# Two 8-head graph-attention layers: projection and attention in one block, f1 and f2 as 16 more columns of W, and the last rows of the last layer settled head by head

## The chip, the cores and the metric

One core of one Trainium2 chip (of eight; the other seven are idle). The metric is the time on the device of one execution in microseconds, lower is better. The core's engines are TensorE (PE in the rows), VectorE (DVE), ScalarE (ACT), GpSimd (POOL) and SyncE (SP), which here only starts transfers. Engines run side by side, each through its own instructions in order, and wait for each other at semaphores.

## The reference

Four layers over N = 3327 nodes with 512 features and one adjacency matrix, each followed by a residual and a layer norm. Layers 2 and 3 are the ones that change:

```python
Wh = einsum('ni,hio->hno', x, W)              # 8 heads of 64 columns
f1 = einsum('hno,ho->hn', Wh, a1); f2 = einsum('hno,ho->hn', Wh, a2)
e = leaky_relu(f1[:, :, None] + f2[:, None, :], 0.2)
attention = softmax(where(adj[None] > 0, e, -9e15), axis=-1)
h_prime = einsum('hnm,hmo->hno', attention, Wh)
x = layernorm(x + elu(h_prime))               # layer 3: the same without elu
```

Layer 0 is a mean over neighbours with two dense products, layer 1 the same attention with one head of 512 columns.

## The kernel before, in words

Nodes are padded to 26 tiles of 128 rows (`T`, `P`). Everything is one core's program, in stages that end in a barrier of all engines (`end_stage`): the fold of layer 0's weights, its aggregation, and then for each attention layer `project` and `attend`. A name in a row begins with its stage: L2p_ is the projection of layer 2, L2a_ its attention.

**`project`**. For each tile t: SP loads 128 rows of y (two buffers: the load of tile t waits for the normalise of tile t-2), ACT normalises them to x (`normalise`, two tiles ahead of the product), stores x and, later, h. PE turns x by four transposes, ACT rounds the transposed tile to `xT_high`, DVE makes the rest `xT_low`, and PE makes h = x W as 12 products of 512 columns (high times high, high times low part of W, low times high; four chunks of 128 each). ACT copies h out of the accumulator; GpSimd adds it to `h_sum` (for the mean of h). In the 8-head layers DVE then makes f1 and f2 of the tile: two multiplications of 512 columns by a1 and a2 and two reductions over each head's 64. After the last tile DVE takes the maximum of f2, GpSimd's `partition_all_reduce` spreads it over the partitions (`f2_max`), b, u and R are made from it (ACT takes the exponentials), PE multiplies `h_sum` by 1/N for `mean_h` and turns f1, which goes to DRAM (`r_scratch`) so that it can be read back as rows. SP loads the first part of the mask behind the last y tile.

**`attend_heads`**. The target rows are cut into four groups of 7, 7, 6 and 6 tiles, and the work into 32 units (group, head): groups 0 and 1 alternate over the heads (units 0 to 15), then group 2 and group 3 run through all heads. A unit is 13 pairs of source tiles. For each pair ACT makes the sign of f1 + f2 (`sign`), DVE turns it with the mask into two one-byte masks (`below`, `above`, ring of 8 pairs), and PE multiplies these with `parts`: three bf16 pieces of the head's values times b and u, 3 x 65 columns, two products per source tile and target tile. `parts` of head 0 are cut in three `PIECES` of 4, 10 and 12 tiles before and during unit 0 (ten DVE steps each), the others behind earlier units. When a unit is done DVE sums its accumulators (`evacuate`), weighs and combines them into `sums`. Finished rows are divided, get the mean for empty rows and the residual, are normalised and stored tile by tile, one small step per pair from unit 16 on (`finish_step`, ten steps per tile, `SPREAD` 10); the six tiles of group 3 only after unit 31.

**`attend_one_head`** (layer 1, rows L1a_) works in 13 chunks of two target tiles. SP loads a chunk's `R` and mask one chunk ahead (two buffers); the first chunk also loads and cuts h of all 26 tiles. For each source tile DVE makes `weights` from R and mask, ACT `w_high`, DVE `w_low`, and PE 12 products of 256 and 258 columns.

**The queues.** SP's transfers, in its program order, go into one queue (q1 of the page), ACT's stores into another (q10). An SP wait in the middle of its program holds back everything that stands behind it.

## Time and profile before

| | us |
|---|---|
| three runs | 3454.65, 3455.49, 3456.73 (median 3455.49) |
| the profiled execution: its time, its span | 3458.3, 3456.5 |
| TensorE busy in the span | 3225.9 |
| layer 2: first product of the projection to first of attention | 1266.8 to 1379.7 |
| layer 3: the same | 2360.2 to 2473.9 |
| last product to the end | 3416.3 to 3456.5 |

Spans are us from the span's start. A busy TensorE is not TensorE at its peak; its products are pipelined, so the time from one to the next says more than the length of one.

### The profile page before, as it was taken

The page shows a single profiled execution, that of the slowest core. Times are in us where ns is not written, and L with a number is a line of the kernel's source. Part 1 is how long each engine was busy: PE and PEld are TensorE (multiplying, and loading weights), DVE is VectorE, ACT ScalarE, POOL GpSimd, SP SyncE. Part 2 cuts the span into 40 slices and gives each one's busy share as a digit, 9 for nine tenths or more (in the row PEclk, how much of TensorE's full clock was granted, in tenths as well). Part 3 has the DMA queues.
Part 4 walks back from the last instruction along what each step waited for, and adds up shares of the span by engine and source line. Part 5 has one row for each costly group of instructions (what it writes and reads, how often), then busy time and mean ns, then how long its engine had stood idle before and what let it go on. Part 6 is the DMA issues. An engine that isn't in the chain of part 4 may idle for free. (4 is left out here: it accounts for less than half of the span.)

```text
span 3456.5 us, 78143 instructions
## 1 busy us (share of the span) xinstructions
PE 3225.9 (93%) x29919; PEld 3012.8 (87%) x29919; DVE 2504.0 (72%) x5155; ACT 2028.4 (59%) x2727; POOL 240.9 (7%) x329
## 2 busy tenths in 40 slices
PE   7999999869999977999999999987699999999995
PEld 4777777759999965999999999985599999999995
DVE  3444443867777768988886777778898887677886
ACT  3222222433333344877877888864587887788782
POOL 1222221300000013000000000003100000000000
PEclk9999999989999988999999999998899999999997
DMA  5444433732211147312213433427622221433341
GB/s 183 131 132 126 133 123 98 233 116 63 64 50 50 53 119 237 100 57 67 87 58 147 154 130 133 153 71 210 205 62 58 87 67 66 187 131 130 133 154 51
DMA packets 183991, 398.52 MB, mean 115 GB/s; under 512 B 77451, under 2 KB 79557, under 8 KB 177599
## 3 DMA queue, kind: packets, MB, share of 16 engines
q1 hardware_dynamic: 152591, 340.18, 30.5%
q10 hardware_dynamic: 31152, 54.81, 4.2%
q8 instruction: 183, 3.00, 0.3%
q14 instruction: 65, 0.53, 0.0%
HBM read 273.95 MB, written 120.99 MB: 114 GB/s over the span
## 5 line engine op out<-in xcount | busy, mean ns | idle before, releaser
L1542 PE MATMUL L3a_acc<-L3a_parts,L3a_above 128*128 128x195 bf16 x5408 | 937.7, 248 | 18.9 <-DVE L3a_above L1316 18.9
L1542 PE MATMUL L2a_acc<-L2a_parts,L2a_above 128*128 128x195 bf16 x5408 | 937.0, 248 | 18.0 <-DVE L2a_above L1316 18.0
L1544 PE MATMUL L3a_acc<-L3a_parts,L3a_below 128*128 128x195 bf16 x5408 | 937.7, 249 | 0.0
L1544 PE MATMUL L2a_acc<-L2a_parts,L2a_below 128*128 128x195 bf16 x5408 | 937.0, 249 | 0.0
L1277 ACT ACTIVATE L2a_sign<-L2a_f_row,L_f 128x896 int8<-128x896 f32 (+1 forms) x832 | 748.5, 976 | 168.9 <-DVE L2a_below L1309 160.2
L1277 ACT ACTIVATE L3a_sign<-L3a_f_row,L_f 128x896 int8<-128x896 f32 (+1 forms) x832 | 747.2, 976 | 151.9 <-DVE L3a_below L1309 143.4
L1542 PEld LDWEIGHTS L3a_acc<-L3a_parts,L3a_above 128*128 128x128 fp8e4 x5408 | 533.1, 99 | 20.1 <-issue 19.8
L1542 PEld LDWEIGHTS L2a_acc<-L2a_parts,L2a_above 128*128 128x128 fp8e4 x5408 | 532.8, 99 | 19.1 <-issue 19.0
L1544 PEld LDWEIGHTS L3a_acc<-L3a_parts,L3a_below 128*128 128x128 fp8e4 x5408 | 527.7, 98 | 0.3
L1544 PEld LDWEIGHTS L2a_acc<-L2a_parts,L2a_below 128*128 128x128 fp8e4 x5408 | 527.5, 98 | 0.2
L418 ACT ACTIVATE ag_maskT<-ag_pT 128x384 fp32r<-128x384 bf16 (+1 forms) x234 | 112.4, 480 | 401.5 <-PE ag_pT L459 385.2
L944 ACT ACTIVATE L1a_w_high<-L1a_weights 128x256 fp32r<-128x256 f32 x338 | 140.8, 417 | 303.9 <-PE L1a_acc L1002 284.2
L1309 DVE TENSOR_TENSOR L2a_below<-L2a_sign,mask 128x448 int32<-128x448 int32 (+1 forms) x416 | 242.7, 584 | 69.6 <-PE L2a_acc L1544 66.0
L500 PE MATMUL ag_pA<-x_high,ag_maskT 128*128 128x512 f32 x676 | 287.0, 425 | 0.2 <-ACT ag_maskT L418 0.2
L1309 DVE TENSOR_TENSOR L3a_below<-L3a_sign,mask 128x448 int32<-128x448 int32 (+1 forms) x416 | 242.8, 584 | 54.2 <-PE L3a_acc L1544 52.9
L500 PE MATMUL ag_pA<-x_low,ag_maskT 128*128 128x512 f32 x676 | 267.8, 396 | 0.0
L1316 DVE TENSOR_TENSOR L3a_above<-L3a_below,mask 128x448 int32<-128x448 int32 (+1 forms) x416 | 242.3, 584 | 0.0
L1316 DVE TENSOR_TENSOR L2a_above<-L2a_below,mask 128x448 int32<-128x448 int32 (+1 forms) x416 | 242.0, 584 | 0.0
L1000 PE MATMUL L1a_acc<-L1a_V_high,L1a_w_high 128*128 128x256 f32 x676 | 193.7, 287 | 22.6 <-ACT L1a_w_high L944 22.3
L1037 DVE TENSOR_TENSOR L1a_w_low<-L1a_weights,L1a_w_high 128x256 fp32r<-128x256 f32 x338 | 143.7, 425 | 80.1 <-ACT L1a_w_high L944 78.3
L1325 DVE TENSOR_REDUCE L2a_halves<-L2a_acc 128x130 f32<-128x390 f32 x208 | 112.0, 559 | 122.3 <-PE L2a_acc L1544 121.9
L1325 DVE TENSOR_REDUCE L3a_halves<-L3a_acc 128x130 f32<-128x390 f32 x208 | 111.6, 559 | 119.1 <-PE L3a_acc L1544 118.6
(270 smaller groups left out, 5008.7 us busy)
## 6 DMA issues: line engine op xcount, KB each, us to landing
L2a_parts<-parts_scratch SPq DMA_DIRECT2D x16, 2535.0 KB, 9.6
L3a_parts<-parts_scratch SPq DMA_DIRECT2D x16, 2535.0 KB, 9.7
ag_adj<-in_adj SPq DMA_DIRECT2D x50, 576.0 KB, 3.8
parts_scratch<-L2a_parts SPq DMA_DIRECT2D x8, 2535.0 KB, 10.1
parts_scratch<-L3a_parts SPq DMA_DIRECT2D x8, 2535.0 KB, 10.4
ag_adj<-in_adj SPq DMA_DIRECT2D x25, 511.5 KB, 5.7
mask<-mask_scratch SPq DMA_DIRECT2D x4, 2912.0 KB, 13.7
mask_scratch<-ag_bytes SPq DMA_DIRECT2D x26, 416.0 KB, 6.0
```

Source lines behind the costliest of these rows:

```text
L418: nc.scalar.activation(maskT[:, c % RING, 0:k].rearrange("p c i -> p (c i)"), pT[:, c % RING, 0:k * P], ACT.Copy, scale=MARK).then_inc(mas ...
L500: last = nc.tensor.matmul(pA[:, p], maskT[:, c % RING, k], values[:, j], start=j == 0 and part == 0, stop=j == T - 1 and part == 1)
L944: nc.scalar.activation(w_high[:, j % 2], weights[:, j % 2], ACT.Copy).then_inc(high_ready, 1)
L1000: nc.tensor.matmul(acc[:, cp, i, 0, 0:HALF], w, values[:, j, 0:HALF], start=starts, stop=ends)
L1037: v.tensor_tensor(w_low[:, j % 2], weights[:, j % 2], w_high[:, j % 2].bitcast(F32), ALU.subtract).then_inc(low_ready, 1)
L1277: nc.scalar.activation(sign[:, at % S_RING, i, 0:cnt * P // 4].bitcast(I8), f1_row[:, n % 2, 0:cnt * P], ACT.Sign, bias=m.f2[:, h, j:j + 1 ...
L1309: v.tensor_tensor(tiles(below[:, at % W_RING], cnt), tiles(sign[:, at % S_RING], cnt), neighbours(g, jp), ALU.bitwise_and).then_inc(below_ ...
L1316: v.tensor_tensor(tiles(above[:, at % W_RING], cnt), tiles(below[:, at % W_RING], cnt), neighbours(g, jp), ALU.bitwise_xor).then_inc(above ...
L1325: v.tensor_reduce(halves[:, i], both.rearrange("p s (q e) -> p s e q", q=3), AX, ALU.add).then_inc(evacuated, 1)
L1542: nc.tensor.matmul(acc[:, tile % 8, 0:COLS], high[:, at % W_RING, j % 2, i * P:(i + 1) * P], parts[:, h % 2, j, 0], start=j == 0, stop=False)
L1544: last = nc.tensor.matmul(acc[:, tile % 8, 256:256 + COLS], low[:, at % W_RING, j % 2, i * P:(i + 1) * P], parts[:, h % 2, j, 1], start=Fa ...
```

## The change

- `project` and `attend_one_head` serve layer 1 alone. Behind its loads of h, SP now also loads W and a1, a2 of **both** 8-head layers, and GpSimd folds them into `W_ext` while attention of layer 1 runs: per layer and vector four multiplications of 128x512, five halving additions and one more (40 instructions in all).
- Layers 2 and 3 are one block each (`heads_layer`): no barrier between projection and attention. W has two halves of 264 columns (256 of W, 8 of `W_ext`), so a tile takes 24 products of 264 columns, and f1 and f2 come out of the accumulator by two small copies (`keep_f`). The products of tile 0 wait for W chunk by chunk.
- The signs and masks of the first four pairs are made during the last eight tiles. SP loads the first mask behind y tile 6, and behind y tile 18 it waits for f1 of the first 14 tiles, stores these and loads the first two rows of f1. PE's h_sum product is replaced by a second `partition_all_reduce`, of 128x512.
- `finish_step` starts a tile every 8 pairs in the last layer. Its six last tiles no longer wait: the mean and the residual are added beforehand (`load_late`, `add_late_mean`), each head is added when its unit is done (`settle`), and `close_late` takes the layer norm of all six at once, half of it on ACT.

```diff
@@ attend_one_head, SP and GpSimd @@
             each_tile(sp, load_h)
+            for n, layer in enumerate(eight):
+                for c in range(C):
+                    sp.dma_start(heads(next_W[:, n, c]), layer["W"][c * P:(c + 1) * P]).then_inc(next_here[n], 16)
+                for k in range(2):
+                    sp.dma_start(heads(next_a[:, n, k]), layer[("a1", "a2")[k]].partition_broadcast(P))\
+                      .then_inc(next_here[n], 16)
             sp.wait_ge(v_ready, T + 2)
             later_chunks(sp, chunk)
+        @block.gpsimd
+            for n in range(2):
+                pool.wait_ge(next_here[n], 16 * (C + 2))
+                for k in range(2):
+                    for c in range(C):
+                        own.link(nc.gpsimd.tensor_tensor(prod[:, c], next_W[:, n, c], next_a[:, n, k], ALU.mult))
+                    for w in (32, 16, 8, 4, 2):
+                        add(lanes[:, :, 0:w], lanes[:, :, 0:w], lanes[:, :, w:2 * w])
+                    add(m.W_ext[:, n, :, :, k * 4:k * 4 + 4], by_half[:, :, :, :, 0], by_half[:, :, :, :, 1])
@@ heads_layer, SP @@
+            for t in range(2, T):
+                load_y(t)
+                if t == 6:
+                    load_mask(0)
+                if t == EARLY + 4:
+                    store_rows(0, m.rows_early)
+                    load_f(0)
+                    load_f(1)
@@ GpSimd, behind its additions @@
+            pool.wait_ge(tops, 2)
+            nc.gpsimd.partition_all_reduce(f2_max[:], f2_top[:], P, RMAX).then_inc(maxed, 1)
+            pool.wait_ge(h_summed, T + 1)
+            nc.gpsimd.partition_all_reduce(mean_h[:], h_sum[:], P, RADD).then_inc(mean_summed, 1)
@@ ACT @@
+            for t in range(T):
+                if t + 2 < T:
+                    normalise_first(t + 2)
+                copy_h(t)
+                if t + 2 < T:
+                    copy_xT(t + 2)
+                store_h(t)
+                if t >= T - 2 * AHEAD:
+                    j = t - T + 2 * AHEAD
+                    if j == 0:
+                        act.wait_ge(f_here[0], 16)
+                    make_sign(0, j)
@@ PE @@
+                for s in range(2):
+                    for n, (a, w) in enumerate(((xT_high, W_high), (xT_high, W_low), (xT_low, W_high))):
+                        for c in range(C):
+                            if t == 0 and s == 0 and n < 2:
+                                pe.wait_ge((W_cut, W_ready)[n], c + 1)
+                            last = nc.tensor.matmul(pH(t)[:, s, 0:HALF], a[:, p, c], w[:, c, s],
+                                                    start=n == 0 and c == 0, stop=n == 2 and c == C - 1)
@@ DVE @@
+            for k, f in enumerate((f1, f2[:, :, t])):
+                v.tensor_copy(f.rearrange("p (s h) -> p s h", s=2),
+                              pH(t)[:, :, first + k * H // 2:first + (k + 1) * H // 2]).then_inc(f_done, 1)
+            def settle(h, s):
...
+            def close_late():
```

SP's rows in layer 1's attention, from its last loads of h (L1a_rows) to the mask of the next chunk. Before:

```order
L915 DMA L1a_rows<-h_scratch 128x512 x2
L895 UNCONDITIONAL_BRANCH
L895 ISA
L909 ISA
L909 DMA L1a_R<-r_scratch 128x256
L910 ISA
L910 DMA mask<-mask_scratch 128x2x3328
```

and in the changed kernel:

```order
L877 DMA L1a_rows<-h_scratch 128x512 x2
L894 DMA L1a_next_W<-in_L_gnn_W 128x8x64 x4
L896 DMA L1a_next_a<-in_L_gnn_a 128x512 x2
L894 DMA L1a_next_W<-in_L_gnn_W 128x8x64 x4
L896 DMA L1a_next_a<-in_L_gnn_a 128x8x64 x2
L857 UNCONDITIONAL_BRANCH
L857 ISA
L871 ISA
L871 DMA L1a_R<-r_scratch 128x256
L872 ISA
L872 DMA mask<-mask_scratch 128x2x3328
```

Twelve transfers now stand ahead of the R and the mask of the next chunk. SP's rows in a projection of the changed kernel (L_ stands for L2_ or L3_; a count runs over equal rows, a row of DMA being one transfer):

```order
L1210 DMA L_y_in<-y_scratch 128x512 x5
L1231 DMA mask<-mask_scratch 128x7x3328
L1210 DMA L_y_in<-y_scratch 128x512 x12
L1215 DMA r_early_scratch<-L_turned 112x128
L1227 DMA L_f_row<-r_early_scratch 128x896 x2
L1210 DMA L_y_in<-y_scratch 128x512 x7
L1281 DMA L_V<-h_scratch 128x4x64
L1281 DMA L_V<-h_scratch 128x10x64
L1215 DMA r_late_scratch<-L_turned 96x128
L1281 DMA L_V<-h_scratch 128x12x64
```

The mask and the rows of f1 stood behind the last y tile before; now 19 and 7 tiles of y stand behind them. DVE's rows behind the last tile of layer 2's projection, before:

```order
L844 TENSOR_REDUCE L2p_f_top<-L_f 128x8
L847 TENSOR_TENSOR L_f<-L_f,L2p_f_max 128x208
L848 TENSOR_SCALAR L_b<-L_f 128x208
...
L862 COPY L2p_rT<-L2p_pR 104x128 x2
L652 UNCONDITIONAL_BRANCH
L1286 UNCONDITIONAL_BRANCH
L1358 TENSOR_TENSOR L2a_rest<-L2a_V,L_b 128x260
```

and now:

```order
L1761 TENSOR_TENSOR L_f_top<-L_f_top,L_f 128x8
L1496 TENSOR_TENSOR L_below<-L_sign,mask 128x448
L1503 TENSOR_TENSOR L_above<-L_below,mask 128x448
L1766 TENSOR_TENSOR L_u<-L_f,L_f_max 128x208
L1475 COPY L_turned<-L_acc 96x128
L1768 TENSOR_TENSOR L_R<-L_f_early,L_f_max 128x8x14
L1769 TENSOR_TENSOR L_R<-L_f_late,L_f_max 128x8x12
L1554 TENSOR_TENSOR L_rest<-L_V,L_b 128x260
```

The two branches between blocks are gone, and of the work behind `f2_max` only `u`, one copy and two additions still stand ahead of the first piece of values.

## Rows read from the trace of the kernel before

**Rows 1.** PE's products, tile view: count, min/median/max ns, first and last start.

```profile
L301 PE MATMUL L2p_pH<-L2p_W_high,L2p_xT_low x104: 388/389/628, 1270.4 to 1354.1; 128*128 128x512 f32 x104
...
L1542 PE MATMUL L2a_acc<-L2a_parts,L2a_above x5408: 244/248/369, 1379.7 to 2320.3; 128*128 128x195 bf16 x194
...
L301 PE MATMUL L3p_pH<-L3p_W_high,L3p_xT_low x104: 388/389/628, 2363.8 to 2446.8; 128*128 128x512 f32 x104
...
L1542 PE MATMUL L3a_acc<-L3a_parts,L3a_above x5408: 244/247/369, 2473.9 to 3416.0; 128*128 128x195 bf16 x194
```

**Rows 2.** Windows of 4 us: PE, PEld, DVE, ACT, POOL busy, granted clock, DMA share, GB/s.

```profile
1380.00:1384.00 4.00, 1.59 (x11) 1.15 (x10) 3.90 (x6) 4.00 (x5) 0.00 (x0) 0.50 1.03 407
1388.00:1392.00 4.00, 4.00 (x47) 3.98 (x45) 3.93 (x7) 2.69 (x3) 0.00 (x0) 0.96 0.00 0
2488.00:2492.00 4.00, 1.94 (x17) 1.66 (x15) 3.93 (x7) 2.38 (x3) 0.00 (x0) 0.86 0.84 173
```

**Rows 3.** Timeline of one projection tile: start, us, engine, line, names, count, [idle].

```profile
1338.20 1.19 PE L301 MATMUL L2p_pH<-L2p_W_high,L2p_xT_high 128*128 128x512 f32 x4
1338.27 0.60 ACT L756 ACTIVATE L2p_h<-L2p_pH 128x512 f32<-128x512 f32 x1 [0.80 <-PE L2p_pH L301]
...
1339.66 0.82 ACT L738 ACTIVATE L2p_x<-L2p_y,L2p_shift,L2p_rstd 128x512 f32<-128x512 f32 x1 [0.30 <-issue]
...
1341.54 1.19 PE L301 MATMUL L2p_pH<-L2p_W_high,L2p_xT_high 128*128 128x512 f32 x4
```

**Rows 4.** Timeline of PE in layer 1's attention, ten products apart.

```profile
1224.83 0.28 PE L1002 MATMUL L1a_acc<-L1a_V_high,L1a_w_high 128*128 128x258 f32 x1
...
1226.04 0.29 PE L1002 MATMUL L1a_acc<-L1a_V_low,L1a_w_high 128*128 128x258 f32 x1
```

**Rows 5.** Transfers by line or tile: first mask, y, x in, a; from issue to landing.

```profile
DMA to landing us min/median/max: 13.0/13.7/14.4
...
DMA to landing us min/median/max: 2.5/3.5/7.3
...
DMA to landing us min/median/max: 2.6/4.9/15.8
...
DMA to landing us min/median/max: 5.1/5.8/5.9
```

**Rows 6.** Timeline of SP's issues and of DVE behind them, layers 1 and 2.

```profile
781.36 0.34 SPq L909 DMA_DIRECT2D L1a_R<-r_scratch  x1
...
788.42 0.48 DVE L1031 SCALAR_TENSOR_TENSOR L1a_weights<-L1a_R,L_u,mask 128x256 f32<-128x256 f32 x1 [7.09 <-DMA mask<-mask_scratch]
...
1257.16 3.52 SPq L662 DMA_DIRECT2D L2p_W<-in_L_gnn_W  x4
...
1262.35 0.49 SPq L665 DMA_DIRECT2D L2p_a<-in_L_gnn_a  x1
```

**Rows 7.** Timeline of GpSimd and DVE at the end of layer 3's projection.

```profile
2449.61 1.26 POOL L696 TENSOR_TENSOR L3p_h_sum<-L3p_h_sum,L3p_h 127x512 f32<-127x512 f32 x1 [2.48 <-ACT L3p_h L756]
2449.83 1.59 DVE L835 TENSOR_TENSOR L3p_prod<-L3p_h,L3p_a 128x512 f32<-128x512 f32 x1
```

**Rows 8.** Timeline of GpSimd: the all-reduce of one column, then of eight.

```profile
712.06 0.38 POOL L700 PARTITION_ALL_REDUCE L1p_f_max<-L1p_f_top  x1 [5.58 <-issue]
...
1362.40 0.40 POOL L700 PARTITION_ALL_REDUCE L2p_f_max<-L2p_f_top  x1 [5.56 <-issue]
```

**Rows 9.** Timeline of DVE: first and last step of head 0's first piece.

```profile
1370.87 0.43 DVE L1358 TENSOR_TENSOR L2a_rest<-L2a_V,L_b 128x260 f32<-128x260 f32 x1 [5.24 <-DMA L2a_V<-h_scratch]
...
1374.51 0.43 DVE L1366 TENSOR_TENSOR L2a_parts<-L2a_rest,L2a_parts 128x260 bf16<-128x260 f32 x1
```

**Rows 10.** Lines of ACT and DVE: count, busy us, mean ns, idle before.

```profile
L1277 ACT ACTIVATE L3a_sign<-L3a_f_row,L_f 128x896 int8<-128x896 f32 (+1 forms) x832 | 747.2, 976 | 151.9 <-DVE L3a_below L1309 143.4 <-DMA L3a_f_row<-r_scratch 7.9
...
L1421 DVE BATCH_NORM_STATS2 stats<-L3a_y 128x6 f32<-128x512 f32 x26 | 18.1, 694 | 0.9
```

**Rows 11.** A window of 27 us in the second half of layer 3's attention.

```profile
3014.00:3041.00 27.00, 27.00 (x316) 27.00 (x314) 22.10 (x55) 23.41 (x29) 0.00 (x0) 1.00 0.36 132
```

More of the change, by code:

```diff
@@ L29 @@
 RMAX = bass.bass_isa.ReduceOp.max
+RADD = bass.bass_isa.ReduceOp.add
 P = 128
@@ L107, in gnn_kernel @@
         ]
-        for n, layer in enumerate(layers, 1):
-            with ExitStack() as whole:
-                m.attention_state(nc, whole, f"L{n}", layer["H"])
-                with ExitStack() as s:
-                    project(nc, s, m, f"L{n}", layer)
-                m.end_stage()
-                with ExitStack() as s:
-                    if layer["H"] == 1:
-                        attend_one_head(nc, s, m, f"L{n}")
-                    else:
-                        attend_heads(nc, s, m, f"L{n}", layer["H"], layer["elu"], out)
-                m.end_stage()
+        one, *eight = layers
+        with ExitStack() as whole:
+            m.attention_state(nc, whole, "L1")
+            with ExitStack() as s:
+                project(nc, s, m, "L1", one)
+            m.end_stage()
+            with ExitStack() as s:
+                attend_one_head(nc, s, m, "L1", eight)
+            m.end_stage()
+        for n, layer in enumerate(eight):
+            with ExitStack() as s:
+                heads_layer(nc, s, m, f"L{n + 2}", n, layer, layer["elu"], out)
+            m.end_stage()
 class Memory:
@@ L1102, with heads_layer @@
 GROUPS = ((0, 7), (7, 7), (14, 6), (20, 6))
-def attend_heads(nc, ctx, m, name, H, elu, out):
+EARLY = GROUPS[2][0]
+def heads_layer(nc, ctx, m, name, n_layer, layer, elu, out):
+    H = 8
     O = D // H
@@ L1171, in finishing @@
         at = (n - BOTH) * PAIRS + jp - LAG
-        return (at // SPREAD, at % SPREAD) if at >= 0 else (None, None)
+        return [(t, at - t * SPREAD) for t in range(HELD) if 0 <= at - t * SPREAD < LENGTH]
     with nc.Block() as block:
@@ new lines, in _ @@
+                if not elu and n == BOTH + H:
+                    load_late()
+            if elu:
+                for t in range(HELD, T):
+                    store(t)
+                    if t + 2 < T:
+                        load_x(t + 2)
+                for p in range(2):
+                    sp.wait_ge(stored[p], stored_before(T, p))
+            else:
+                for k in range(0, LATE, 2):
+                    sp.wait_ge(late_normal, k // 2 + 1)
+                    sp.dma_start(out[(HELD + k) * P:(HELD + k + 1) * P], late[:, k]).then_inc(late_stored, 16)
+                for p in range(2):
+                    sp.wait_ge(stored[p], stored_before(HELD, p))
+                sp.wait_ge(late_stored, 16 * (LATE + 1))
@@ L1321, in evacuate @@
                 dve.wait_ge(tile_done, tile + 1)
+                if tile == 0:
+                    for p in range(2):
+                        dve.wait_ge(x_stored[p], stored_before(T, p))
+                        dve.wait_ge(h_stored[p], stored_before(T, p))
+                    dve.wait_ge(h_summed, T + 1)
                 if i == 0 and n > 0:
@@ L1353, in cut_values @@
                     dve.wait_ge(part, before + s)
+                if before == 0 and s5 == 0:
+                    dve.wait_ge(exps, x + 1)
                 at = slice(j0, j0 + js)
@@ new lines, in _ @@
+            for c in range(C):
+                dve.wait_ge(W_cut, c + 1)
+                v.tensor_tensor(W_low[:, c], W[:, c], W_high[:, c].bitcast(F32), ALU.subtract).then_inc(W_ready, 1)
+                if c % 2:
+                    cut_xT(c // 2)
+            for t in range(T):
+                if t == T - 1:
+                    dve.wait_ge(f_done, 2 * (T - 1))
+                    v.tensor_reduce(f2_top[:], f2[:, :, 0:T - 1], AX, ALU.max).then_inc(tops, 1)
+                keep_f(t)
+                if t + 2 < T:
+                    cut_xT(t + 2)
+                if t == EARLY + 2:
+                    turn_out(0)
+                pair, odd = divmod(t - T + 2 * AHEAD - 2, 2)
+                if pair >= 0 and not odd:
+                    select_below(0, pair)
+                    select_above(0, pair)
@@ L1484, in _ @@
+            own.link(v.tensor_tensor(R[:, :, EARLY:T], f1_late[:], top(T - EARLY), ALU.add))
             for s in range(STEPS):
                 cut_first(0, s)
+            own.link(v.tensor_scalar(R[:], R[:], 1 - SLOPE, -U_SHIFT, ALU.mult, ALU.add))
+            v.tensor_scalar(R[:], R[:], R_TOP, None, ALU.min).then_inc(args, 1)
+            for s in range(STEPS):
+                cut_first(1, s)
             for n, (g, h) in enumerate(UNITS):
-                for jp in range(PAIRS):
+                for jp in range(AHEAD if n == 0 else 0, PAIRS):
```

543 lines of the change are left out of this document (381 added, 162 removed).

## The prediction

> **What bounds the kernel now.** I read the tile views of PE's products first, to find where each stage begins and ends. Between the last product of a projection and the first of attention lie 25.2 us in layer 2 (1354.1 plus 0.4 for the product itself, to 1379.7) and 26.7 us in layer 3 (2446.8 + 0.4 to 2473.9) [rows 1]. In between everything is PE's: attention's products follow one another without a hole (27.00 of 27 us busy in a window of the second half, VectorE 22.10) [rows 11]. Behind the last product there is a tail of 40.2 us, the six late tiles one after another, from 3416.3 (3416.0 [rows 1] and the pair's second product) to the end of the span at 3456.5. So three things can give time: the two gaps, the tail, the projection loop. The projection loop then: one tile takes 3.34 us (1338.20 to 1341.54), PE has no idle time in it, and ACT works 0.60 + 0.60 + 0.82 us on it (copy of h, the like copy of the turned x, normalise) [rows 3]. The normalised x of tile t+2 is ready at 1340.5, when PE is nearly done with the products of tile t: it comes just in time, so a late y tile stops PE.
>
> The clock: in 1380 to 1384, behind the gap, 0.50 was granted (1.2 GHz, half speed), and 0.96 by 1388 to 1392; a hole of 2.06 us (4.00 less 1.94 busy) at 2488 was enough for 0.86 in its window [rows 2]. So a hole costs its length and some us at half speed behind it.
>
> **The sum, by parts** (us; plus is slower).
>
> *Layer 1, the twelve added loads.* They stand in SP's program ahead of the R and the mask of the second chunk. Each is 256 KB in pieces of 256 B, as six transfers at the start of layer 2's projection are: the first issued at 1257.16, the last at 1262.35, landed 5.8 later [rows 5, 6], so six take about 11 and twelve 19 to 21 (2 of latency counted once). Before, R was issued at 781.36 and VectorE, idle for 7.09, got its mask at 788.42 [rows 6]. If a queue serves in order, R and mask now come behind 19 us of data issued from 777.3 on, and land near 799. That queue is in order as far as rows tell: an x tile lands after 2.6 at best, and after 15.8 when it is issued behind a mask, which alone takes 13.0 to 14.4 [rows 5]. PE has nothing else to do there: **+11**.
>
> *Layer 1, GpSimd's fold.* GpSimd's addition of 127x512 took 1.26 us, and a VectorE multiplication that began 0.22 after it took 1.59 instead of the usual 0.69; it ended 0.55 after GpSimd did [rows 7]. So it stood until GpSimd was done. The fold is 16 such operations (21 us) and halving additions that sum to 1008 + 16 columns x 4 lanes, about 5.4 us a pass, 22 in all: 43 us of GpSimd. The first layer's data lands near 788, so some 32 us of it meet the second chunk, where each source tile needs two VectorE operations with two inputs in SBUF (0.48 and 0.42) per 12 products of 0.121 us (ten take 1.21) [rows 4, 6], 1.45 us. If the two engines alternate, VectorE makes 26 operations in 32 + 12 us, 13 source tiles instead of 30: 25 lost. If it always slips in both its operations, 13. No cost at all is excluded only by rows 7. I take **+20**, bounds 0 and 31. The Trainium skill (SBUF — State Buffer, "Who interferes with whom") has this as an exclusive lock between GpSimd and VectorE operations with two SBUF inputs, held for the whole instruction; the trace agrees (1.59). By that rule the fold costs 13 to 31, without it nothing.
>
> *Start of the projections.* The first product no longer waits for all of W's low part, two steps of about 0.69 (VectorE over 512 columns) [rows 10]: **-1.4** each, -2.8.
>
> *Projection loop.* Products of 256 and 258 columns follow at 0.121 us, those of 512 at about 0.229 (12 of them and four transposes of 0.14 fill 3.34) [rows 3, 4]. 24 of 264 columns: 24 x 0.123 = 2.95 against 2.75, so 0.18 to 0.2 a tile, **+4.7** per layer, +9.4. VectorE's four operations of 0.69 fall away, but PE was the limit. In the last eight tiles ACT gets a sign of 0.98 [rows 10] on top: 0.60 + 0.60 + 0.82 + 0.98 and two store issues of 0.35 are 3.7, with the semaphores 3.9; six tiles lose 0.35: **+2** per layer, +4.
>
> *The mask behind y tile 6.* Tile 7's load is issued 3 us behind the mask and lands with it, about 14.7 after the mask's issue; for no hole it would have to land 9.6 after (three tiles of 3.5, less the 3.0 at which the mask is issued, plus 2.1, the point in a tile at which ACT takes it). Hole **5.1**, and 1.9 for half speed: +7 per layer, +14. The y loads of before landed in 2.5 to 7.3 [rows 5], and the mask had no y behind it.
>
> *The rows of f1 behind y tile 18.* SP comes there when tile 16 is normalised, and stands until VectorE has copied the turned f1, behind tile 18's low part: 5.6 us into tile 16. Store 1.9, two row loads issued: y tile 19 is issued at 8.5 us, behind 896 KB of rows, and lands at 13.5 (12 to 14.5). It was due at 5.6. Hole **7.9**, and 2.8 for half speed: +10.7 per layer, +21.4. Queued behind SP's wait is all that PE lives on.
>
> *The gaps.* Let E be the last product's end. VectorE's copies 0.5, h copied by ACT 1.15, GpSimd's last addition 1.3, then the all-reduce: 5.56 idle and 0.40 in layer 2, 5.58 and 0.38 in layer 1 [rows 8], so it ends 5.96 behind GpSimd's last addition whatever else was ready: E + 8.4. Then u 0.4, copy 0.25, R 0.65, and ten steps of the first piece 4.1 (1370.87 to 1374.51 + 0.43) [rows 9]: PE starts at **E + 13.9**, not E + 25.2 and 26.7. That gives -11.3 and -12.8, **-24.1**. The masks made ahead give nothing: they were never last, the values are. Unit 0 itself stays fed as before, since pieces 2 and 3 have the same VectorE steps.
>
> *The second all-reduce* starts as soon as the first is done. The rows have 0.38 for one column and 0.40 for eight [rows 8]; that slope gives 1.9 us for 512, proportion to eight columns 25.6. If it holds VectorE as in rows 7, u waits for it. I take the slope, the only thing that two rows give: **+2** per layer, +4. The Trainium skill (GPSIMD Engine Reference, "Cross-partition — where GPSIMD wins") has 247.7 us for a reduction over the partitions of 128x2048; a quarter of that, an estimate of 62, would be +120 for both layers; no row here shows it.
>
> *Tail.* Behind the last product: evacuate, weigh, combine 1.9; four steps of `settle` 1.6; six bn_stats of 0.69 [rows 10] 4.3; small ones 2.1; then three normalises on ACT with their issues 3.7, and the last store 2.9: 16.5 against 40.2, **-23.7**. SPREAD 8 adds about 1.6 and `settle` 1.3 to VectorE's 22.10 of 27 [rows 11]: 25, hidden still; if PE were faster by a tenth they would show. The unit with the late means is over 27: **+1**.
>
> Sum: 11 + 20 - 2.8 + 9.4 + 4 + 14 + 21.4 - 24.1 + 4 - 23.7 + 1 = **+34.2**. On the profiled execution's 3458.3 that is 3492.5; it was 2.8 above the median of the runs, so **3490**.
>
> **Rivals.** A measurement of this kernel tells 0.2% (7 us) from nothing.
> - *SP's queue is never late*: y tiles arrive in time behind mask and rows, and the second chunk's R does. Takes away 11 + 14 + 21.4 = 46.4: **3443**, faster. For it: the median y landing of 3.5 and two buffers. Against: 15.8 behind a mask [rows 5]. It decides from a landing under 9.6 behind the mask's issue and under 5.6 us into tile 16. 0.13.
> - *GpSimd doesn't hold VectorE in the fold* (its operations slip between): -20, **3470**. Against: rows 7. 0.15.
> - *The wide all-reduce is in proportion, and holds VectorE*: + 2 x 23.6, **3537**. For: eight columns may be a single step of it. 0.17.
> - *Nothing moves* (halves of the first two together): about 3455. 0.10.
> - The forecast: 0.45, own range 3474 to 3506.
>
> The range 3450 to 3540 leaves out most of the first rival and what lies above the third. Faster 0.13, same 0.10, slower 0.77.
>
> **What would show it.** Layer 1: VectorE idle until about 799 on the mask, then its two steps per source tile stretched while GpSimd works, PE holes there. Each projection: two PE holes of 5 and 8 us, ended by ACT's normalise, itself released by a y transfer; tiles 3.5 apart; PE's first attention product 14 to 16 behind the projection. GpSimd: one all-reduce row of 128x512 and its length. Tail about 16.5. Wrong if y tiles land within 5 us behind the mask, if VectorE's steps in layer 1 stay at 0.48 and 0.42, or if the wide all-reduce is long and VectorE or the mean's first use waits for it.

## The result, and the profile after

The changed kernel takes **3478.59 us** (median of 4 runs, 3476.91 to 3480.24); the kernel before, run beside it, 3455.07 (3453.80 to 3456.73). The ratio is 1.0068, with a 95% interval of 1.0050 to 1.0085: slower, by 0.7%. The profiled execution took 3480.24 with a span of 3478.4, against 3458.3 and 3456.5.

The tile views of PE again give the borders of the stages: count, min/median/max ns, first and last start. A hole, in what follows, is time in which PE stands idle between two of its products. Layer 1's last attention product, then attention and projection of layers 2 and 3 together; the third fence is the same view cut to layer 2's projection.

```profile
L986 PE MATMUL L1a_acc<-L1a_V_high,L1a_w_low x676: 277/283/420, 729.4 to 1269.3; 128*128 128x258 f32 x169
```

```profile
L1884 PE MATMUL L_acc<-L_parts,L_above x10816: 246/248/373, 1418.0 to 3461.7; 128*128 128x195 bf16 x197
L1886 PE MATMUL L_acc<-L_parts,L_below x10816: 248/249/373, 1418.1 to 3461.8; 128*128 128x195 bf16 x197
...
L1843 PE MATMUL L_acc<-L_W_high,L_xT_low x416: 278/285/422, 1295.4 to 2504.5; 128*128 128x264 f32 x139
```

```profile
L1843 PE MATMUL L_acc<-L_W_high,L_xT_high x208: 278/287/589, 1293.5 to 1400.5; 128*128 128x264 f32 x104
```

Layer 1's attention ends at 1269.3 instead of 1241.4. Layer 2's projection runs from 1293.5 to about 1401.8 (last start 1401.5), 108.3 us instead of 87.7, and attention starts at 1418.0, 16.2 behind it instead of 25.2 [rows 1]. The last product starts at 3461.8, and the span ends 16.6 later instead of 40.4 (the last start before is 3416.1, not the 3416.3 of the table). So the gap and the tail gave what they were to give, and layer 1 and the two projections took more.

**Layer 1.** SP's issues, then VectorE's first step of the second chunk (timelines), then VectorE's lines from 798 to 836, each shape by itself (count, busy, mean ns):

```profile
777.81 3.25 SPq L894 DMA_DIRECT2D L1a_next_W<-in_L_gnn_W  x4
...
787.58 2.48 SPq L896 DMA_DIRECT2D L1a_next_a<-in_L_gnn_a  x2
790.44 0.98 SPq L871 DMA_DIRECT2D L1a_R<-r_scratch  x1
791.61 0.38 SPq L872 DMA_DIRECT2D mask<-mask_scratch  x1
```

```profile
798.91 0.62 DVE L1015 SCALAR_TENSOR_TENSOR L1a_weights<-L1a_R,L_u,mask 128x256 f32<-128x256 f32 x1 [16.80 <-DMA mask<-mask_scratch]
```

```profile
L1015 DVE SCALAR_TENSOR_TENSOR L1a_weights<-L1a_R,L_u,mask 128x256 f32<-128x256 f32 x15 | 16.1, 1075 | 17.5 <-DMA mask<-mask_scratch 16.8
L1021 DVE TENSOR_TENSOR L1a_w_low<-L1a_weights,L1a_w_high 128x256 fp32r<-128x256 f32 x14 | 15.5, 1111 | 0.0
L1057 DVE SCALAR_TENSOR_TENSOR L1a_rows<-L1a_neg,L1a_rows 128x512 f32<-128x512 f32 x1 | 2.9, 2851 | 0.0
L1041 DVE TENSOR_SCALAR L1a_acc<-L1a_acc,L1a_rden 128x512 f32<-128x512 f32 x1 | 0.7, 747 | 0.0
L1045 DVE SCALAR_TENSOR_TENSOR L1a_acc<-L_mean_h,empty,L1a_acc 128x512 f32<-128x512 f32 x1 | 0.7, 744 | 0.0
L1062 DVE BATCH_NORM_STATS2 stats<-L1a_rows 128x512 f32 x1 | 0.7, 681 | 0.0
```

Issuing the twelve loads takes SP until 790.1; VectorE has its mask at 798.9 instead of 788.4 [rows 6]. The mask is issued at 791.61 instead of 781.88, and takes 7.1 from its issue to its landing instead of 6.3. So 9.7 of the 10.5 us are SP's later issue, and only 0.8 a longer way of the mask itself. Why SP took 0.93 (median) to issue one of the W loads, where a load of y takes 0.33, is not shown. Then GpSimd holds VectorE. The two steps per source tile take 1.08 and 1.11 us instead of 0.48 and 0.42; the residual, whose two inputs are both in SBUF, takes 2.85 instead of 0.68. What has at most one data input there is untouched: 0.75 for a scaling in the accumulator, 0.74 for the mean's addition to it, 0.68 for bn_stats, as before the change. The Trainium skill (SBUF — State Buffer, "SBUF: two separate sides") draws the line just there: a VectorE operation contends if it is in a two-port mode, or if it has two SBUF inputs and the GpSimd operation beside it reads SBUF. The trace agrees: 1.08, 1.11 and 2.85 on one side of the line, 0.68 to 0.75 on the other.

**The projections.** SP's timeline behind y tile 6, PE's holes in layer 2 with what ended them, the wait in front of ACT's normalise of y tile 19, and windows over the first hole:

```profile
1305.38 0.44 SPq L1231 DMA_DIRECT2D mask<-mask_scratch  x1
1308.39 3.71 SPq L1210 DMA_DIRECT2D L_y_in<-y_scratch  x2
```

```profile
1322.02 1.11 PE L1829 MATMUL L_acc<-ident,L_x_out 128*128 128x128 f32 x4 [5.75 <-ACT L_x_out L1347]
1372.49 0.90 PE L1829 MATMUL L_acc<-ident,L_x_out 128*128 128x128 f32 x3 [7.48 <-ACT L_x_out L1347]
```

```profile
1371.62 0.81 ACT L1347 ACTIVATE L_x_out<-L_y_in,L_shift,L_first_rstd 128x512 f32<-128x512 f32 x1 [8.56 <-DMA L_y_in<-y_scratch]
```

```profile
1316.00:1320.00 4.00, 0.27 (x3) 0.06 (x1) 0.24 (x2) 0.00 (x0) 0.08 (x1) 0.99 1.03 401
1320.00:1324.00 4.00, 1.98 (x9) 1.99 (x10) 0.20 (x1) 2.24 (x4) 0.84 (x1) 0.50 0.25 40
```

Behind its first products a projection has just two holes, 5.75 and 7.48 us, and behind each the clock is at half speed (0.50 granted). During the first the transfers move 401 GB/s: the mask, with y tile 7 behind it. From issue to landing a y tile takes 3.6 us at the median and 12.7 at most. The second hole begins on SP: it issues nothing between 1354.0 and the store of f1 at 1364.01, and y tile 19 only at 1366.45. In layer 3 the holes are 5.69 and 7.47. Outside them a tile takes 3.38 us, also in the last eight, where ACT makes a sign per tile.

**The gap.** GpSimd and VectorE between projection and attention of layer 2:

```profile
1402.76 1.27 POOL L1333 TENSOR_TENSOR L_h_sum<-L_h_sum,L_h_out 127x512 f32<-127x512 f32 x1 [1.31 <-ACT L_h_out L1365]
1410.05 0.40 POOL L1335 PARTITION_ALL_REDUCE L_f_max<-L_f_top  x1 [6.02 <-issue]
1410.35 3.36 POOL L1337 PARTITION_ALL_REDUCE L_mean_h<-L_h_sum  x1
...
1410.47 2.44 DVE L1766 TENSOR_TENSOR L_u<-L_f,L_f_max 128x208 f32<-128x208 f32 x1 [5.02 <-POOL L_f_max L1335]
```

The wide all-reduce took 3.36 us, and `u` stood beside it: 2.44 instead of 0.38 (its time in experiment 5). With this the gap is 16.2 in layer 2 and 15.9 in layer 3.

### The profile page after: what moved, and what is told of

Same layout as the page of the kernel before. It is cut to its first block and busy times, and to the rows that moved or that the text cites. A ratio compares the mean times of both kernels' runs of the same rounds, so it can differ in the third digit from the quotient of the medians.

```text
span 3478.4 us, 77979 instructions
## 1 busy us (share of the span) xinstructions
PE 3243.3 (93%) x30539; PEld 3064.9 (88%) x30539; DVE 2403.4 (69%) x5016; ACT 2031.2 (58%) x2727; POOL 280.6 (8%) x375
## 5 line engine op out<-in xcount | busy, mean ns | idle before, releaser
L1884 PE MATMUL L_acc<-L_parts,L_above 128*128 128x195 bf16 x10816 | 1875.7, 248 | 37.3 <-DVE L_parts L1562 37.3
L1886 PE MATMUL L_acc<-L_parts,L_below 128*128 128x195 bf16 x10816 | 1875.6, 249 | 0.0
L1375 ACT ACTIVATE L_sign<-L_f_row,L_f 128x896 int8<-128x896 f32 (+1 forms) x1664 | 1499.6, 976 | 348.5 <-DVE L_below L1496 345.4
L1884 PEld LDWEIGHTS L_acc<-L_parts,L_above 128*128 128x128 fp8e4 x10816 | 1066.4, 99 | 39.1 <-issue 31.2
L1886 PEld LDWEIGHTS L_acc<-L_parts,L_below 128*128 128x128 fp8e4 x10816 | 1055.6, 98 | 0.5
L1496 DVE TENSOR_TENSOR L_below<-L_sign,mask 128x448 int32<-128x448 int32 (+1 forms) x832 | 485.9, 585 | 116.4 <-PE L_acc L1886 104.2
L1503 DVE TENSOR_TENSOR L_above<-L_below,mask 128x448 int32<-128x448 int32 (+1 forms) x832 | 485.1, 585 | 0.9
L1517 DVE TENSOR_REDUCE L_halves<-L_acc 128x130 f32<-128x390 f32 x416 | 224.0, 560 | 233.5 <-PE L_acc L1886 232.6
L984 PE MATMUL L1a_acc<-L1a_V_high,L1a_w_high 128*128 128x256 f32 x676 | 194.2, 287 | 23.9 <-ACT L1a_w_high L928 23.7
L984 PE MATMUL L1a_acc<-L1a_V_high,L1a_w_low 128*128 128x256 f32 x676 | 180.7, 288 | 27.6 <-DVE L1a_w_low L1021 27.6
L986 PE MATMUL L1a_acc<-L1a_V_high,L1a_w_high 128*128 128x258 f32 x676 | 193.3, 286 | 0.0
L986 PE MATMUL L1a_acc<-L1a_V_low,L1a_w_high 128*128 128x258 f32 x676 | 193.1, 286 | 0.0
```

Source lines behind the costliest of these rows:

```text
L984: nc.tensor.matmul(acc[:, cp, i, 0, 0:HALF], w, values[:, j, 0:HALF], start=starts, stop=ends)
L986: last = nc.tensor.matmul(acc[:, cp, i, 1, 0:HALF + 2], w, values[:, j, HALF:D + 2], start=starts, stop=ends)
L1375: nc.scalar.activation(sign[:, at % S_RING, j % 2, 0:cnt * P // 4].bitcast(I8), f1_row[:, n % 2, 0:cnt * P], ACT.Sign, bias=f2[:, h, j:j + ...
L1496: v.tensor_tensor(tiles(below[:, at % W_RING], cnt), tiles(sign[:, at % S_RING], cnt), neighbours(g, jp), ALU.bitwise_and).then_inc(below_ ...
L1503: v.tensor_tensor(tiles(above[:, at % W_RING], cnt), tiles(below[:, at % W_RING], cnt), neighbours(g, jp), ALU.bitwise_xor).then_inc(above ...
L1517: v.tensor_reduce(halves[:, i], both.rearrange("p s (q e) -> p s e q", q=3), AX, ALU.add).then_inc(evacuated, 1)
```

## The experiments

Each kernel is the changed one with the edit shown, timed against the kernel before in the same session; the ratio has its 95% interval. "Less" and "more" are differences of medians, to the changed kernel's 3478.6 where nothing else is named. The kernel before took 3455.07 to 3456.89 in the four sessions, so 2 us of such a difference can be the session's, and the parts are read from the traces.

**1. The loads behind the third chunk's.**

```diff
             each_tile(sp, load_h)
+            sp.wait_ge(v_ready, T + 2)
+            chunk(1, 1)
+            chunk(2, 0)
             for n, layer in enumerate(eight):
...
-            sp.wait_ge(v_ready, T + 2)
-            later_chunks(sp, chunk)
+            with sp.Fori(0, (CH - 3) // 2) as pair:
+                for q in range(2):
+                    chunk(pair * 2 + 3 + q, (1 + q) % 2)
```

> The changed kernel (3478.6) with its twelve loads of W, a1 and a2 issued behind the loads for the third chunk of layer 1's attention instead of ahead of those for the second; GpSimd's fold is the same and follows the loads, now in the third chunk or so. Theory (SP's queue serves in order, the loads cost 11 us because R and mask come behind them; the fold holds VectorE wherever it lies): 11 less, about 3467.5; VectorE waits about 7 us for the second chunk's mask as before, layer 1's last product at 1258 instead of 1269, PE's holes beside the fold stay, about 17 us. Rival A (all 27.9 us of layer 1 are the loads): about 3450.7. Rival B (the loads cost nothing, all is the fold): 3478.6.

Measured: 3473.65, ratio 1.0055 (1.0038 to 1.0072), 5 less where 11 were expected. The mask is there at 788.25, as in the kernel before; but layer 1's attention (first to last start of its last product, line 986 in the view above) is 536.3 us instead of 539.9 (before: 512.3). Windows of 12 us around the fold (PE, PEld, DVE, ACT, POOL busy, clock, DMA, GB/s) show why:

```profile
828.00:840.00 12.00, 12.00 (x102) 12.00 (x101) 9.07 (x21) 4.70 (x11) 1.65 (x2) 1.00 1.01 222
840.00:852.00 12.00, 7.06 (x53) 6.24 (x51) 12.00 (x11) 1.75 (x5) 11.22 (x11) 1.00 0.57 146
852.00:864.00 12.00, 8.46 (x53) 8.04 (x54) 11.76 (x15) 1.67 (x4) 11.22 (x11) 0.86 0.16 46
```

VectorE is full with 11 instead of 21 instructions as soon as GpSimd works, and PE does half. All 47 us of the fold now meet VectorE at work; in the changed kernel the first 12 of them (786.9 to 798.9) lay in the wait for the mask. The loads gave back their 10.5 (where they now lie they cost nothing, as experiment 9 shows), and the fold took 24 instead of 17.

**2. The fold left out**: GpSimd sets `W_ext` to zero, so f1 and f2 are zero and the output is not the reference's. The loads stay.

```diff
-                for k in range(2):
-                    for c in range(C):
...
+            nc.gpsimd.memset(m.W_ext[:], 0.0).then_inc(folded, 1)
```

> The changed kernel with the loads where they are, but GpSimd's 40 operations of the fold left out: it only sets W_ext to zero, so f1 and f2 are zero and the output is not the reference's. Theory: VectorE's weights and low parts in the second chunk go back to 0.48 and 0.42 us, and the layer is shorter by what the fold costs, 28 - 11 = 17 us: about 3462, PE still idle to about 800 for the late R and mask. Rival A (the fold costs nothing, the loads alone do it): 3478.6. Rival B (all 28 are the fold): 3450.7.

Measured: 3460.57, 1.0012 (1.0003 to 1.0022), 18 less. VectorE's first step is still late (797.93, waiting 16.43 for the mask), but from there its weights take 0.48 and its low parts 0.42; the attention is 522.2 us long. So the fold costs 17.7 and the loads 9.9. Neither rival holds.

**3. The mask in seven pieces**, behind y tiles 6 to 12.

```diff
-                if t == 6:
-                    load_mask(0)
+                if 6 <= t < 6 + GROUPS[0][1]:
+                    i = t - 6
+                    sp.dma_start(m.mask[:, 0, i:i + 1]..., m.mask_rows[i:i + 1]...).then_inc(mask_here[0], 16)
```

> The changed kernel with the first mask of layers 2 and 3 loaded in seven transfers of one target tile each, behind y tiles 6 to 12, instead of in one behind y tile 6. The same bytes in the same queue. Theory (y tile 7 stands behind 3 MB in an ordered queue): the hole of 5 us behind tile 6 and the half-speed stretch behind it vanish, 7 us per layer, 14 in all: about 3464.5. Rival (the stream as such slows y, whatever its pieces): no change, 3478.6, seven small holes instead of one.

Measured: 3459.76, 1.0013 (1.0004 to 1.0023), 19 less; its trace has 2.4 less ahead of layer 1's attention and 2.2 less in it, which no edit touches (stages of the same code differ by so much between these kernels, as below too). The first hole is gone in both layers without seven small ones in its place; the second stays, 7.35 and 7.58. From the first to the last high product layer 2's projection takes 98.9 instead of 107.0 and layer 3's 97.7 instead of 105.8: 8.1 each. The same bytes in the same queue cost nothing when no y tile stands behind more than one piece. The Trainium skill (DMA: Bandwidth & Descriptors, "Queues, rings and completion order") has each DMA engine consume descriptors in ring order, and SP's transfers in one row of such rings; the runs agree.

**4. The rows of f1 behind y tiles 20 and 22.**

```diff
-                if t == EARLY + 4:
+                if t == EARLY + 6:
                     store_rows(0, m.rows_early)
                     load_f(0)
+                if t == EARLY + 8:
                     load_f(1)
```

> The changed kernel with the store of the first f1 rows and the load of the first row behind y tile 20, the second row behind y tile 22, instead of all three behind y tile 18. Theory (SP stands at its wait for the turned f1, and y tile 19 is queued behind it): the hole of 7 us and the half-speed stretch vanish, 10 us per layer: 3458 (3457 to 3461). Rival A (the transfers, not the wait, delay y): the hole only moves to y tile 21 with 3 to 5 us, and half comes back: about 3468. Rival B (ACT now waits for the late row in front of the first sign and stops PE instead): 3478.

Measured: 3463.83, 1.0020 (1.0011 to 1.0030), 15 less of the 20 expected: projections of 98.3 and 100.9. The 7.5 us hole has become 1.04 in layer 2 and 2.94 in layer 3. ACT's row in layer 3 shows the rest:

```profile
2464.92 1.04 ACT L1376 ACTIVATE L_sign<-L_f_row,L_f 128x896 int8<-128x896 f32 x1 [3.12 <-DMA L_f_row<-r_early_scratch]
```

ACT stands 3.12 for the row in front of the first sign, and the next normalise is queued behind it: rival B, in small.

**5. The wide all-reduce behind two pieces of head 0's values, 6. with GpSimd's last two additions behind the first all-reduce as well, 7. the wide one behind all three pieces.** The edits in GpSimd's program:

```diff
+# 6: for t in range(T - 2): add_h(t), the other two additions below
             pool.wait_ge(tops, 2)
             nc.gpsimd.partition_all_reduce(f2_max[:], f2_top[:], P, RMAX).then_inc(maxed, 1)
+            pool.wait_ge(part, 2 * STEPS)        # 5 and 6; 3 * STEPS in 7
+# 6: for t in range(T - 2, T): add_h(t)
             nc.gpsimd.partition_all_reduce(mean_h[:], h_sum[:], P, RADD).then_inc(mean_summed, 1)
```

> The changed kernel with GpSimd's wide all-reduce (the mean of h, 3.36 us in the changed kernel's trace) waiting until two of the three pieces of head 0's values are cut. Theory (VectorE's u of 128x208 stood 2.44 us beside it instead of about 0.4): the gap between projection and attention falls from 16.2 to about 14.2 us, 2 per layer: 3474.6, and the all-reduce costs PE nothing where it now lies, since VectorE has slack there. Rival (the gap is bound by the first pieces' values, whatever u took, or VectorE loses the same later and PE with it): 3478.6.

> As the previous one, and the additions of tiles 24 and 25 to the sum of h also come behind the all-reduce of the maximum, so that GpSimd's last addition before that all-reduce is the one of tile 23, some 7 us before the maximum is ready. It asks where the 5.6 to 6.0 us ahead of each all-reduce come from. Theory A (GpSimd needs them behind its last ordinary instruction and spends them while it waits for the maximum): the all-reduce starts about 1.5 us behind the last product, 7 sooner, 14 in all: 3474.6 - 14 = 3460. Theory B (they begin only when the maximum is there): only the copy of h and the addition leave the path, about 1.7 per layer: 3471.

> The changed kernel with the wide all-reduce waiting for all three pieces of head 0's values instead of two. With two, the gap in front of attention was 2.2 us shorter, but a hole of PE that was 2.7 us became 4.6 with another of 1.1, in the stretch where VectorE cuts the rest of head 0's values and makes the masks, and the time did not change. Theory (the hold costs nothing only where VectorE has slack, and that is from unit 1 on): 2 to 2.5 us per layer come back, 3474. Rival (what the gap gives is lost elsewhere anyway, since unit 0 is as long as VectorE's steps in it): 3478.6.

Measured: 5 took 3478.86 (1.0062, 1.0045 to 1.0079), 6 took 3472.50 (1.0044, 1.0027 to 1.0061), 7 took 3472.13 (1.0048, 1.0033 to 1.0063). PE's holes from the gap to the end of unit 0 in layer 2, in the changed kernel, then in 5, in 7 and in 6:

```profile
1417.95 0.32 PE L1884 MATMUL L_acc<-L_parts,L_above 128*128 128x195 bf16 x1 [15.53 <-DVE L_parts L1562]
1425.48 0.26 PE L1884 MATMUL L_acc<-L_parts,L_above 128*128 128x195 bf16 x1 [0.47 <-DVE L_parts L1562]
1438.34 0.26 PE L1884 MATMUL L_acc<-L_parts,L_above 128*128 128x195 bf16 x1 [2.66 <-DVE L_parts L1562]
```

```profile
1413.99 0.32 PE L1885 MATMUL L_acc<-L_parts,L_above 128*128 128x195 bf16 x1 [13.35 <-DVE L_parts L1563]
1421.52 0.26 PE L1885 MATMUL L_acc<-L_parts,L_above 128*128 128x195 bf16 x1 [1.07 <-DVE L_parts L1563]
...
1436.30 0.34 PE L1885 MATMUL L_acc<-L_parts,L_above 128*128 128x195 bf16 x1 [4.58 <-DVE L_parts L1563]
```

```profile
1410.01 0.32 PE L1885 MATMUL L_acc<-L_parts,L_above 128*128 128x195 bf16 x1 [13.20 <-DVE L_parts L1563]
1417.54 0.26 PE L1885 MATMUL L_acc<-L_parts,L_above 128*128 128x195 bf16 x1 [1.21 <-DVE L_parts L1563]
1430.40 0.34 PE L1885 MATMUL L_acc<-L_parts,L_above 128*128 128x195 bf16 x1 [2.66 <-DVE L_parts L1563]
```

```profile
1410.53 0.33 PE L1891 MATMUL L_acc<-L_parts,L_above 128*128 128x195 bf16 x1 [8.36 <-DVE L_parts L1569]
1434.86 0.34 PE L1891 MATMUL L_acc<-L_parts,L_above 128*128 128x195 bf16 x1 [6.60 <-DVE L_parts L1569]
```

In 5 the gap gives 2.2 (15.53 to 13.35), and the holes of unit 0 take 2.5 back (5.65 in all instead of 3.13): VectorE's `above` beside the all-reduce takes 2.55 instead of 0.62, in the stretch where VectorE is nearly full and PE waits for its pieces. In 7 the same all-reduce starts at 1430.52, behind the last piece and behind PE's last hole (though not yet in unit 1, as was intended), and holds VectorE for the same 1.9; the holes of unit 0 are 3.9 in all instead of 5.7. From layer 2's first attention product to layer 3's first product are 979.7 us in the changed kernel, 982.3 in 5, 979.7 in 7 and 984.2 in 6. The median of 7 is 6.5 below the changed kernel's. 2.3 of that a layer is the gap. The traces differ by another 4.7 ahead of layer 1's attention and in it, where the edit touches nothing, so only the gap's 4.6 are shown to be its work.

Experiment 6 answers where the 5.6 to 6.0 us ahead of every all-reduce come from. GpSimd's rows:

```profile
1396.20 1.30 POOL L1334 TENSOR_TENSOR L_h_sum<-L_h_sum,L_h_out 128x512 f32<-128x512 f32 x1 [2.06 <-ACT L_h_out L1372]
1403.35 0.39 POOL L1339 PARTITION_ALL_REDUCE L_f_max<-L_f_top  x1 [5.86 <-ACT L_h_out L1372]
1418.09 3.19 POOL L1334 TENSOR_TENSOR L_h_sum<-L_h_sum,L_h_out 128x512 f32<-128x512 f32 x2 [14.35 <-DVE L_parts L1569]
1427.18 3.52 POOL L1344 PARTITION_ALL_REDUCE L_mean_h<-L_h_sum  x1 [5.91 <-issue]
```

The first all-reduce begins 5.86 behind the addition of tile 23 although the maximum is made only 1.3 before it (last high product at 1400.3, then about 1.3 us of products and three small VectorE steps). That is theory A: the time runs from the end of GpSimd's last ordinary instruction, and passes while it waits. The gap falls to 8.36, 7.2 less. The kernel got only 6 of the 18.6 expected, since the additions (3.19) and the all-reduce (3.52) now held VectorE in unit 0, where PE stood 6.60 instead of 2.66. The 18.6 also held 4 for experiment 5's edit, which gave nothing.

**8. The order on SP mended**: edits 1, 3, 4 and 5 together, and signs and masks made ahead one tile later.

> The changed kernel with its order on SP mended: the twelve loads behind the third chunk's, the mask in pieces, the rows of f1 behind y tiles 20 and 22, and the signs and masks made ahead begin one tile later (ACT stood 3.1 us for the row in front of the first sign when the rows came later); the wide all-reduce waits for two pieces. GpSimd's fold is as it was. Theory (the parts add up: 5 for the loads, of which the fold takes back some since all of it now meets VectorE, 16 for the mask, 18 for the rows, 4 for the all-reduce): 3435. Rival (the holes share a cause, so that the sum is smaller): 3445 or above.

Measured: 3444.31, 0.9965 (0.9953 to 0.9978): faster than the kernel before, but at the rival's 3445. What was missing: the all-reduce behind two pieces gave nothing (experiment 5; 4 us were put down for it), and y tile 21 still stood behind the store and the row, as ACT's row in layer 3 shows.

```profile
2448.02 0.81 ACT L1355 ACTIVATE L_x_out<-L_y_in,L_shift,L_first_rstd 128x512 f32<-128x512 f32 x1 [3.69 <-DMA L_y_in<-y_scratch]
```

**9. The fold on VectorE.** 32 operations of 512 columns, eight in each of chunks 4 to 7:

```diff
+                if s < C:
+                    own.link(v.tensor_tensor(prod[:, s], next_W[:, n, s], next_a[:, n, k], ALU.mult))
+                else:
+                    own.link(v.tensor_reduce(m.W_ext[:, n, c, :, k * 4:k * 4 + 4], per_head[:, c], AX, ALU.add))
...
+                    if folds is not None and j in (0, 6, 7, 8, 12, 17, 18, 24):
+                        fold(folds * 8 + (0, 6, 7, 8, 12, 17, 18, 24).index(j))
```

> The previous one with the fold of W, a1 and a2 moved from GpSimd to VectorE: 16 multiplications and 16 sums over 64 columns of 128x512, one between the steps of every third or so source tile in chunks 4 to 7 of layer 1's attention, where VectorE has about 0.5 us to spare per source tile of 1.45. Theory (what cost was GpSimd's hold on VectorE, not the work): another 24 less, 3411, layer 1's attention as long as before (512 us). Rival (VectorE's own 22 us of fold stop PE as well, since its two rings of weights are only two deep): up to 0.2 us per operation, 6 us, 3417, and beyond if more.

Measured: 3421.17, 0.9898 (0.9881 to 0.9914), 23 less than 8. Layer 1's attention is 512.3 us, as before the change. A window of 24 us in which VectorE folds:

```profile
928.00:952.00 24.00, 24.00 (x202) 24.00 (x202) 20.53 (x47) 8.64 (x20) 0.00 (x0) 1.00 0.22 63
```

The same fold, 0.68 us an operation, 22 us in all, is free on VectorE, which was busy for 281 of the 360 us from 880 to 1240 before the change and for 20.5 to 22.4 of 24 while it folds; on GpSimd, idle until then, it cost 17 to 24.

**10. The old tail** in the changed kernel: the six late tiles one by one behind the last unit, a tile every ten pairs.

> The changed kernel with the tail of the kernel before: the six late tiles one after another behind the last unit, ten steps each, a tile every ten pairs, no load of their x ahead, no step per head. Theory: the tail goes from 16.5 back to 40.2 us and nothing else moves, 23.7 more, and 1 less for the late means that cost nothing in the trace: 3502. Rival (the steps per head and the closer spacing also cost PE something in the last units, so that the new tail was worth less than its own length): under 3500.

Measured: 3498.76, 1.0127 (1.0111 to 1.0142), 20.2 more. In its trace the last product starts at 3455.6 and the span ends 40.3 later, and from layer 3's last high product of the projection to the last of attention are 958.2 us in both. So the tail is worth 23.7, and the steps per head cost nothing. By its time alone the run would be the rival's (under 3500); but the 3.5 that are missing lie in what the edit doesn't touch: in the trace 2.5 ahead of layer 1's attention and 2.7 in layer 2's projection (104.3 instead of 107.0 between the high products).

**11. All that paid, together**: edits 1, 3 and 9, the store of the rows behind y tile 20, their loads behind 21 and 23, signs one tile later, and GpSimd's last two additions with the wide all-reduce behind all three pieces.

> All edits that paid, together: loads behind the third chunk's, the fold on VectorE, the mask in pieces, the store of the f1 rows behind y tile 20 and their loads behind y tiles 21 and 23 (a y tile stood 3.7 us behind the row before), signs one tile later, the maximum's all-reduce ahead of GpSimd's last two additions, and these with the wide all-reduce behind all three pieces. From 3421.2 of the kernel with VectorE's fold: 5 less per layer for the gap (10.2 instead of 15.3 us between the start of the last four high products and attention), 2 less per layer for the hold moved out of unit 0, 1 to 3 less per layer for the residual y hole: 3402. Rival (unit 0 is bound by VectorE, and what the gap gives it waits for later): 3412.

Measured: **3403.11** (3402.38 to 3404.78), ratio **0.9849** (0.9835 to 0.9862), 1 from the forecast and 1.5% below the kernel before. PE's holes in layer 2, from gap to unit 1, and the all-reduces:

```profile
1364.56 0.33 PE L1911 MATMUL L_acc<-L_parts,L_above 128*128 128x195 bf16 x1 [9.29 <-DVE L_parts L1589]
...
1384.95 0.34 PE L1911 MATMUL L_acc<-L_parts,L_above 128*128 128x195 bf16 x1 [2.66 <-DVE L_parts L1589]
```

```profile
1356.30 0.40 POOL L1358 PARTITION_ALL_REDUCE L_f_max<-L_f_top  x1 [5.72 <-DVE L_f_top L1788]
1384.98 3.19 POOL L1353 TENSOR_TENSOR L_h_sum<-L_h_sum,L_h_out 128x512 f32<-128x512 f32 x2 [28.29 <-DVE L_parts L1589]
1394.96 3.26 POOL L1363 PARTITION_ALL_REDUCE L_mean_h<-L_h_sum  x1 [6.79 <-issue]
```

The gap is 9.29 and not the 8.36 of experiment 6: `u` starts at 1359.16, 2.5 behind the end of the first all-reduce (1.4 there), since VectorE first makes a pair of masks from a sign that ACT now makes one tile later. No hole is left in the projections; between first and last high product they take 87.8 and 87.4 us, against 107.0 and 105.8.

## Why the prediction was right

The forecast was 3490 with 3450 to 3540, slower; it is 3478.6. By the steps of the sum (us, both layers), read from the spans and from first and last starts:

| step | forecast | measured | from |
|---|---|---|---|
| twelve loads | +11 | +10.5 | VectorE's first step behind the mask at 798.9 against 788.4; experiment 2: 9.9 |
| GpSimd's fold | +20 | +17.1 | attention +27.6 less the loads; experiment 2: 17.7 |
| starts | -2.8 | -2.4 | last product of attention to the first of the next projection: 25.4 to 24.2 and 39.9 to 38.7 |
| mask and rows, their holes | +35.4 | +37.6 | projections, changed kernel less experiment 11: 19.2 and 18.4 |
| loop and signs | +13.4 | +3.1 | projections 108.3 and 107.1 against 87.7 and 87.0, less the holes |
| gaps with second all-reduce | -20.1 | -19.8 | 25.2 to 16.2 and 26.7 to 15.9 |
| tail | -23.7 | -23.8 | 40.4 to 16.6 |
| layer 2's attention | 0 | +0.4 | 940.6 to 941.0 |
| late means | +1 | -1.1 | layer 3's attention 942.2 to 941.1 |
| sum | +34.2 | +21.6 | span +21.9 |

- **Loads**: right in size, in mechanism only in part. The step had R and mask issued as early as before and landing behind 19 us of queued data; in the trace SP reaches them 9 to 10 us late, and the mask's own transfer is only 0.8 longer. That the loads' place in SP's program is the cause is shown by experiment 1, where the mask is back at 788.25.
- **Fold**: right in mechanism, near in size. It was put between full alternation (25 lost) and always slipping in (13): VectorE ended up at 24 instructions in 24 us (804 to 828) where it made 44 before. The fold lasted 47 us instead of 43, 35 of them beside VectorE's work instead of 32. (The six additions of a pass have 2016 columns in all; "1008 + 16 columns x 4 lanes" is not their sum, but the 5.4 us are near the 5.7 to 6.3 measured.)
- **Mask and rows**: right. The rival that SP's queue is never late is out; the holes were to be 5.1 and 7.9 and are 5.75 and 7.48. Of the two, the mask's is the queue's (pieces cure it), and the rows' is SP's wait together with the transfers behind it; experiment 4 moved both at once, so their shares are not told apart.
- **Loop**: this term failed, in the step "24 of 264 columns: ... so 0.18 to 0.2 a tile". The products did take 3.03 us instead of 2.87 of a tile, but the four transposes between them take 0.35 instead of 0.47, so a tile is 3.38 instead of 3.34. The step priced the added columns and took the rest of the tile as fixed; why the transposes became shorter is open.
- **Signs**: "six tiles lose 0.35" failed too. The tiles stay at 3.38. The step added up ACT's times and its issues; in the trace the copy of the turned x starts 0.50 behind the copy of h, and the sign, 1.04 long, is followed by the normalise 0.95 behind its start. Between two of ACT's copies of h are 3.38 us with 0.61 idle.
- **Second all-reduce**: +2 a layer was right by its cost (VectorE held 2.06), and that was luck: the all-reduce took 3.36, not the slope's 1.9, and held VectorE for only a part of it. In proportion it would have been 25.6, so that rival is out. So is the estimate of 62 that was worked out from the Trainium skill (GPSIMD Engine Reference, "Cross-partition — where GPSIMD wins"): its 247.7 us are those of another operation, and no price for this one.
- **Gaps and tail**: right within 0.3. But "they were never last", of the masks made ahead, was a wrong reading. In the kernel before, head 0's first piece was done at 1374.94 [rows 9], and PE started another 4.8 us later, at 1379.7, when the first `above` was made. VectorE's row of it, and the line of PE's `above` products (count, busy, mean ns, idle before and what ended it):

```profile
1378.97 0.62 DVE L1316 TENSOR_TENSOR L2a_above<-L2a_below,mask 128x448 int32<-128x448 int32 x1
L1542 PE MATMUL L2a_acc<-L2a_parts,L2a_above 128*128 128x195 bf16 x5408 | 937.0, 248 | 18.0 <-DVE L2a_above L1316 18.0
```

The sum came out right because it ended at the first piece, which holds only if the masks are there by then. So 4.8 of the 9.0 that layer 2's gap gave lay behind the first piece, in masks and in steps of the second piece between them. No run here makes the masks late in the changed kernel, so what they are worth there is argued and not shown.

Together the loop and the signs account for 10.3 of the 12.3 between the forecast sum and the spans' difference (+34.2 and +21.9).

## What to carry to other kernels

A big transfer in a queue that feeds a two-deep loop can stop the loop: here one of 13 to 14 us made a hole of 5.75, and cost 8.1 with the half-speed stretch behind it. Cut it into pieces that fit a step, and put a wait in the program of the issuing engine only where nothing due stands behind it. Idle GpSimd is no spare VectorE: its operations on SBUF held VectorE's operations with two SBUF inputs (24 instructions in 24 us instead of 44), so place them where VectorE has slack, or give the work to VectorE itself. A hold or a wait that is moved must be followed to where it lands: here the same hold of 1.9 us was free behind the last of head 0's pieces, and cost 2.5 ahead of it.

## What the runs showed of the hardware that I had not expected

- The 5.6 to 6.8 us ahead of a `partition_all_reduce` run from GpSimd's last ordinary instruction, and pass while it waits for its data (5.86 and 5.72 in experiments 6 and 11; 6.79 behind the additions in 11). Between two all-reduces there is nothing (1410.05 and 1410.35).
- The all-reduce of 128x512 took 3.26 to 3.52 us, that of eight columns 0.40: neither proportion nor the slope from one column. VectorE is held for about 2 us of it, not all.
- A VectorE operation with two SBUF inputs can stand for the whole of the GpSimd operation that it meets: `weights` took 2.41 beside the halving addition of 1024 columns, which took 2.43 (803.87 and 803.57).
